# Where the path weights of a fused convolution and attention kernel are made: by copy, or block by block on three engines

## Chip, cores and metric

The kernel runs on one core of a Trainium2 chip. The metric is the device time of one execution in microseconds (us), the median of the runs. Engines: PE is TensorE, DVE VectorE, ACT ScalarE, POOL GpSimd, SP SyncE, which issues all DMAs here.

## What is computed

```python
# layer 0: x is 4 x 256 x 56 x 56, 32 paths of 4 channels
y = relu(bn(einsum('bchw,kc->bkhw', x, w1) + b1))            # 128 channels
y = relu(bn(grouped_conv3x3(y, w2) + b2))
y = einsum('bphxy,pch->bpcxy', y, w3) + b3                   # every path: 4 -> 256
y = relu(bn_paths(y, g3, be3))
x = bn(sum over paths(y) + x)
# layer 1: attention over the 3136 pixels of each image
q, k, v = Wq x, Wk x, Wv x
x = gamma * (v softmax(q^T k)^T) + x
```

## The kernel before

An image is cut into 7 chunks of 448 pixels; with 4 images that makes 28 chunks. Layer 0 runs in passes over them: first convolution, statistics, second convolution (27 matmuls a chunk, high and low halves of the fp32 values apart), normalisation, and a Gram product of the 128 channels from which the variance of every path follows without computing the paths. Then comes the path loop, then layer 1, which is two thirds of the span.

**The path loop.** For each chunk and each of the 32 paths TensorE multiplies path_w[:, p] (98 rows by 256 columns) with a staged block of the chunk (98 rows by 448 pixels). One path is one item: two matmuls into two of the eight PSUM banks, so that four items are in flight (slots). The 98 rows of a block of 8 paths are: 32 rows that meet y_hi (r = 0, weights ws_hi), 32 that meet y_lo (r = 1, ws_hi again), 32 that meet y_hi (r = 2, ws_lo), and two rows of ones that meet the bias, high and low. VectorE takes 22 items of a chunk and adds their ReLU to the chunk's sum (L1135). ScalarE takes 10, of the paths BY_ACT = 1, 4, 8, 11, 14, 17, 20, 24, 27, 30: it writes their ReLU into one of four buffers (relu_chunk, L852), and GpSimd adds these (sum_chunk, L731). The order of items is written out by period_items: the first chunk (c = 0) goes to VectorE alone for most paths, one after the other on one sum; its first items stand between ScalarE's items of chunk 1. So the first matmuls of the loop are, in order, paths 1 and 4 of chunk 1 (ScalarE), paths 0 and 1 of chunk 0 (VectorE), path 8 of chunk 1 (ScalarE), paths 2 and 3 of chunk 0. The fifth of these goes to the slot of the second. VectorE starts the sum of chunk 1 and of every later one only when GpSimd's ten adds of that chunk are in (it waits for pool_added).

**Ahead of the loop.** When the Gram product is done (gram_done), GpSimd sets the ones rows of all 16 staged blocks (16 memsets, L714, semaphore ones_rows). VectorE works out the scale of every path and output channel, w3 times it (tmp[3]), its halves ws_hi and ws_lo (L1093 to L1095, ws_ready), then the bias and its halves (L1098 to L1101, bias_ready). block_weights (L276) makes the block of weights of eight paths in one tensor_tensor: 32 partitions by 8 x 256, the scale row times the mask groups. VectorE makes r = 0 for all four blocks, GpSimd r = 2 for blocks 2 and 3, ScalarE r = 2 for paths 0 to 15, one path an instruction (L831). SyncE, in this order: waits for ones_rows, issues the 12 staging DMAs of chunk 0 (load_staged, L525, three a block) and x of chunks 0 and 1 (load_x, L530), waits for path_w_ready, copies r = 0 to r = 1 (L542, 1 MB), waits for bias_ready, copies the two bias rows (L547), and stages chunks 1 to 3. TensorE waits for everything of path_w at once, and before the first item of a chunk for its staged rows.

The helper link adds a wait for the instruction itself, so a linked instruction of VectorE starts when the one before has ended.

Of the kernel before, what the change touches and what calls it, by code (L numbers as in the profile page):

```python
# [13 lines left out]
F32 = mybir.dt.float32  # L14
F32R = mybir.dt.float32r
ALU = mybir.AluOpType
# [22 lines left out]
BROWS = PART // BLOCKS  # L39
KROWS = 3 * BROWS + 2  # L40
# [92 lines left out]
def conv_attention_kernel(nc, x, w1, b1, g1, be1, w2, b2, g2, be2, w3, b3, g3, be3, g4, be4,  # L133
# [137 lines left out]
    def sem(name):  # L271
        return nc.alloc_semaphore(name)
# [3 lines left out]
    def block_weights(engine, r, t, g):  # L276

        rows = slice(g * BROWS, (g + 1) * BROWS)
        return engine.tensor_tensor(  # L279
            path_w[r * BROWS:(r + 1) * BROWS, g * BPATHS:(g + 1) * BPATHS, :],  # L280
            t[rows, :].bitcast(F32).unsqueeze(1).to_broadcast([BROWS, BPATHS, CIN]),
            groups[rows, g * BROWS:(g + 1) * BROWS:HDIM].unsqueeze(2)
            .to_broadcast([BROWS, BPATHS, CIN]), ALU.mult)

# [86 lines left out]
    path_w_ready = sem("path_w_ready")  # L371
    path_w_low = sem("path_w_low")
# [100 lines left out]
    with nc.Block() as block:  # L473
# [3 lines left out]
        def _(sp):  # L477
# [51 lines left out]
            def load_x(j, b):  # L529
                sp.dma_start(x_again[b % 2][:, :, :], x_v[b][:, :, bass.ds(j * CHUNK, CHUNK)])\  # L530
                  .then_inc(x_again_in[b % 2], 16)
# [3 lines left out]
            sp.wait_ge(ones_rows, SUMS * BLOCKS)  # L535
            load_staged(0, 0)
            for b in range(2):
                load_x(0, b)


            sp.wait_ge(path_w_ready, 1)
            sp.dma_start(path_w[BROWS:2 * BROWS].bitcast(F32), path_w[0:BROWS].bitcast(F32))\  # L542
             .then_inc(path_rows_copied, 16)
            sp.wait_ge(bias_ready, 1)
            for r, t in ((0, bias_hi), (1, bias_lo)):
                row = 3 * BROWS + r
                sp.dma_start(path_w[row:row + 1, :, :].bitcast(F32), t[0:PART:HDIM, :].bitcast(F32))\  # L547
                  .then_inc(path_rows_copied, 16)

# [137 lines left out]
        def _(pool):  # L687
# [30 lines left out]
            for g in range(BLOCKS // 2, BLOCKS):  # L718
                block_weights(pool, 2, ws_lo, g).then_inc(path_w_low, 1)
# [52 lines left out]
        def _(act):  # L772
# [55 lines left out]
            for p in range(PATHS // 2):  # L828
                g = p // BPATHS
                rows = slice(g * BROWS, (g + 1) * BROWS)  # L830
                A(path_w[2 * BROWS:3 * BROWS, p, :], ws_lo[rows, :].bitcast(F32), ACT.Identity,  # L831
                  scale=groups[rows, p * HDIM:p * HDIM + 1]).then_inc(path_w_low, 1)
# [131 lines left out]
        def _(dve):  # L964
# [8 lines left out]
            def copy(dst, src):  # L973
                return dve.tensor_copy(dst, src)  # L974
# [86 lines left out]
            with dve.Fori(0, NCH) as j:  # L1061
                for b in range(BATCH):
# [30 lines left out]
            link(dve.tensor_tensor(tmp[3][:, :], w3_t[:, :], tmp[2][:, :], ALU.mult))  # L1093
            link(copy(ws_hi[:, :], tmp[3][:, :]))
            link(dve.tensor_tensor(ws_lo[:, :], tmp[3][:, :], ws_hi[:, :].bitcast(F32),  # L1095
                                   ALU.subtract))
            dve.sem_inc(ws_ready, 1)
# [5 lines left out]
            dve.sem_inc(bias_ready, 1)  # L1103

            for g in range(BLOCKS):
                link(block_weights(dve, 0, ws_hi, g))
            dve.sem_inc(path_w_ready, 1)
# [217 lines left out]
        def _(pe):  # L1325
# [111 lines left out]
            pe.wait_ge(path_w_ready, 1)  # L1437
            pe.wait_ge(path_w_low, PATHS // 2 + BLOCKS // 2)
            pe.wait_ge(path_rows_copied, 48)
# [7 lines left out]
            def period(like, turn=0):  # L1447

                for pos, item in enumerate(period_items(like)):
# [9 lines left out]
                    p, s = (BY_ACT if kind == "act" else by_dve)[i], 2 * (pos % PAIRRING)  # L1459
                    for k in range(HALVES):  # L1460
                        ins = mm(ps[:, s + k, 0:CHUNK], path_w[:, p, k * PART:(k + 1) * PART],
                                 staged[c % SUMS][p // BPATHS][:, :])
# [185 lines left out]
```

## Time and profile before

| | |
|---|---|
| median of 3 runs | 3018.52 us (3015.82 to 3021.6) |
| profiled execution | 3021.66 us, span 3019.9 us, mean granted clock 0.946 |
| busy share of the span | PE 92%, PEld 77%, DVE 75%, ACT 56%, POOL 48% |
| path loop, all matmuls of L1327 from staged | x1792, 555.3 us busy |
| VectorE, L1135 | x625, 631.6 us busy |
| GpSimd, L731 | x243, 513.5 us busy |
| last matmul of the path loop starts | 1008.9 us |

Times in the rows are us from the start of the span unless marked ns. A row of a timeline merges instructions of a kind that follow each other; behind it stands, in brackets, how long the engine had been idle before it, and what released it. SPq is the time that SyncE takes to issue a DMA, not the transfer. PEclk is the granted clock of TensorE, 1.00 for 2.4 GHz and 0.50 for 1.2 GHz.

### The profile page before, as it was taken

To read this page: it belongs to the slowest core of one execution; us is meant where nothing else is said; L and a number is where in the kernel's file an instruction comes from. 1 tells how busy PE (TensorE), PEld (TensorE's weight loads), DVE (VectorE), ACT (ScalarE), POOL (GpSimd) and SP (SyncE) were. 2 spreads that over 40 slices of the span, in tenths; PEclk is the share of its full clock that TensorE was granted. 3 is DMA by queue.
4 is the path that set the end of the run, shared out by engine and by line. 5 is a ranking of instruction groups with operands and counts; after the bars stand their busy time and mean duration, and the time that the engine had idled before them with its cause. 6 is when DMAs were issued, how large, how long until landed. Compare 5 with 4: busy or idle time off the path is not lost.

```text
span 3019.9 us, 47042 instructions
## 1 busy us (share of the span) xinstructions
PE 2769.8 (92%) x12817; PEld 2335.6 (77%) x12817; DVE 2276.2 (75%) x3383; ACT 1687.6 (56%) x3086; POOL 1462.7 (48%) x1000
## 2 busy tenths in 40 slices
PE   7996488888888699999999999999999999999997
PEld 3885355555555589998888998989999888999996
DVE  3417699999999658777767778775877776677777
ACT  4314245545545256666656666665666665666665
POOL 3000499999998014544433444551444443344445
PEclk9998688988888699999999999999999999999999
DMA  6000312222221411111142111123111114100000
GB/s 190 0 0 0 76 46 80 68 64 75 73 66 55 149 40 62 61 43 55 62 136 75 45 43 55 61 86 110 62 61 43 55 61 131 41 26 24 24 24 18
DMA packets 121033, 184.72 MB, mean 61 GB/s; under 512 B 22514, under 2 KB 110898, under 8 KB 120882
## 3 DMA queue, kind: packets, MB, share of 16 engines
q1 hardware_dynamic: 120914, 183.37, 19.4%
q8 instruction: 46, 0.75, 0.1%
q14 instruction: 73, 0.60, 0.1%
HBM read 111.57 MB, written 51.38 MB: 54 GB/s over the span
## 4 chain that ended last, share of the span: by engine, by line
PE 73%; issue 12%; DVE 10%; POOL 1%; ACT 1%; DMA 1%; SPq 1%; DVEq 1%; POOLq 0%; ACTq 0%
PE ps L1327 72%; DVE buf L1135 5%; DVE p_lo L1208 1%; POOL buf L731 1%; DVE p_f L1275 1%; DMA xq_lo<-lo_spill 1%; SPq L483 0%; PE ps L1552 0%; DVEq L1124 0%; ACT y_raw L814 0%; DVE path_w L279 0%; DMA x_ring<-in_x 0%; PE ps L1413 0%; DVE y_hi L974 0%; DVE y_lo L1070 0%
## 5 line engine op out<-in xcount | busy, mean ns | idle before, releaser
L758 POOL TENSOR_TENSOR p_sum<-p_f,p_sum 128x448 f32<-128x448 f32 (+1 forms) x644 | 761.9, 1183 | 677.0 <-DVE p_lo L1208 674.7
L1327 PE MATMUL ps<-staged,path_w 98*128 98x448 f32 x1792 | 555.3, 449 | 138.0 <-DVE buf L1135 95.9
L1135 DVE SCALAR_TENSOR_TENSOR buf<-ps,buf 128x896 f32<-128x896 f32 x625 | 631.6, 1086 | 22.4 <-issue 10.4
L1201 DVE TENSOR_TENSOR row_max<-ps,row_max 128x448 f32<-128x448 f32 (+1 forms) x644 | 399.6, 620 | 313.8 <-ACT scores L898 313.5
L1327 PEld LDWEIGHTS ps<-staged,path_w 98*128 98x128 f32 x1792 | 365.3, 226 | 327.8 <-DVE buf L1135 260.2
L925 ACT ACTIVATE p_hi<-p_f 128x448 fp32r<-128x448 f32 (+1 forms) x700 | 405.1, 579 | 334.1 <-PE ps L1327 329.6
L1208 DVE TENSOR_TENSOR p_lo<-p_f,p_hi 128x448 fp32r<-128x448 f32 (+1 forms) x700 | 542.8, 776 | 2.7 <-ACT p_hi L925 0.9
L1327 PE MATMUL ps<-p_hi,v_hi 128*128 128x448 f32 (+1 forms) x1400 | 524.1, 374 | 18.3 <-DVE p_lo L1208 17.5
L731 POOL TENSOR_TENSOR buf<-buf,buf 128x896 f32<-128x896 f32 x243 | 513.5, 2113 | 48.6 <-ACT buf L852 29.1
L1327 PE MATMUL ps<-xq_hi,t_hi 128*128 (+3 forms) x1400 | 529.2, 378 | 0.9 <-DVE v_lo L1173 0.9
L1327 PE MATMUL ps<-p_hi,v_lo 128*128 128x448 f32 (+1 forms) x1400 | 513.7, 367 | 0.0
L1327 PE MATMUL ps<-p_lo,v_hi 128*128 128x448 f32 (+1 forms) x1400 | 513.7, 367 | 0.0
L1327 PE MATMUL ps<-xq_lo,t_hi 128*128 (+3 forms) x1400 | 512.7, 366 | 0.0
L1327 PE MATMUL ps<-xq_hi,t_lo 128*128 (+3 forms) x1400 | 512.4, 366 | 0.0
L919 ACT ACTIVATE p_f<-p_f 128x448 f32<-128x448 f32 (+1 forms) x700 | 398.8, 570 | 135.4 <-DVE p_f L1275 126.2
L1275 DVE TENSOR_TENSOR p_f<-scores,ps 128x448 f32<-128x448 f32 (+1 forms) x700 | 424.1, 612 | 41.6 <-POOL p_sum L758 38.7
L898 ACT ACTIVATE scores<-ps 128x448 f32<-128x448 f32 (+1 forms) x700 | 377.6, 539 | 123.9 <-PE ps L1327 90.8
L852 ACT ACTIVATE buf<-ps 128x896 f32<-128x896 f32 x270 | 248.1, 919 | 328.8 <-PE ps L1327 326.0
L1327 PEld LDWEIGHTS ps<-p_hi,v_hi 128*128 128x128 f32 (+1 forms) x1400 | 263.6, 188 | 63.3 <-DVE p_lo L1208 36.8
L1327 PEld LDWEIGHTS ps<-xq_lo,t_hi 128*128 128x128 f32 (+1 forms) x1400 | 260.4, 186 | 32.1 <-issue 9.0
L1327 PEld LDWEIGHTS ps<-xq_hi,t_hi 128*128 128x128 f32 (+1 forms) x1400 | 260.3, 186 | 32.1 <-issue 5.4
L1327 PEld LDWEIGHTS ps<-p_hi,v_lo 128*128 128x128 f32 (+1 forms) x1400 | 264.0, 189 | 22.5
(177 smaller groups left out, 2754.0 us busy)
## 6 DMA issues: line engine op xcount, KB each, us to landing
xq_hi<-hi_spill SPq DMA_DIRECT2D x43, 448.0 KB, 4.0
xq_lo<-lo_spill SPq DMA_DIRECT2D x43, 448.0 KB, 4.6
x_ring<-in_x SPq DMA_DIRECT2D x28, 448.0 KB, 4.4
staged<-y_hi SPq DMA_DIRECT2D x224, 56.0 KB, 2.0
x_again<-in_x SPq DMA_DIRECT2D x28, 448.0 KB, 3.5
s_spill<-buf SPq DMA_DIRECT2D x28, 448.0 KB, 3.2
x_res<-s_spill SPq DMA_DIRECT2D x28, 448.0 KB, 4.2
out<-o_buf SPq DMA_DIRECT2D x28, 448.0 KB, 2.9
```

The lines of the kernel that those rows point to most:

```text
L731: pool.tensor_tensor(sums[b][:, :, :], act_out[(b * N_ACT + k) % ACTRING][:, :, :], (sums[b] if k else x_again[b % 2])[:, :, :], ALU.add). ...
L758: pool.tensor_tensor(p_sum[0:m, :], p_f[0:m, i % FRING], (p_f[0:m, 0] if i == 1 else p_sum[0:m, :]), ALU.add)\
L852: A(act_out[(b * N_ACT + k) % ACTRING][:, :, :], ps[:, s:s + 2, 0:CHUNK], ACT.Relu).then_inc(act_read, 1)
L898: A(scores[0:m, i], ps[0:m, i % SRING, 0:CHUNK], ACT.Copy).then_inc(s_evac, 1)
L919: A(p_f[0:m, i % FRING], p_f[0:m, i % FRING], ACT.Exp).then_inc(exp_done, 1)
L925: A(p_hi[0:m, i % PRING], p_f[0:m, i % FRING], ACT.Copy).then_inc(hi_done, 1)
L1135: dve.scalar_tensor_tensor(acc, ps[:, s:s + 2, 0:CHUNK], 0.0, acc if i or like else x_again[0][:, :, :], ALU.max, ALU.add).then_inc(dve_re ...
L1201: dve.tensor_tensor(row_max[0:m, :], ps[0:m, i % SRING, 0:CHUNK], scores[0:m, 0] if i == 1 else row_max[0:m, :], ALU.max)\
L1208: dve.tensor_tensor(p_lo[0:m, i % PRING], p_f[0:m, i % FRING], p_hi[0:m, i % PRING].bitcast(F32), ALU.subtract)\
L1275: dve.tensor_tensor(p_f[0:m, i % FRING], scores[0:m, i], ps[0:m, BANK_MAX, 0:CHUNK], ALU.subtract)\
L1327: return nc.tensor.matmul(out, lhsT, rhs, start=start, stop=stop)
```

## The change

SyncE no longer waits for ones_rows; TensorE does, before its first item. VectorE works out the bias and its halves first, then ws_hi and ws_lo, and makes r = 0 of block 0 only. The copy of r = 0 to r = 1 is gone, and so are the waits path_w_ready and path_w_low. GpSimd makes r = 2 of all four blocks, and behind that of blocks 1 to 3 the second half (paths 4 to 7 of the block) of r = 1. ScalarE makes r = 1 of block 0, and then for each of blocks 1 to 3 all of r = 0 and the first half of r = 1, a path an instruction, from ws_hi. SyncE issues x of chunk 0, waits for bias_ready, copies the bias rows, issues x of chunk 1 and goes on with the staging of chunk 1. TensorE waits at the first item for bias rows and VectorE's block, and at the first use of a block g for ScalarE's rows and GpSimd's pieces up to that block. Sizes, engines and order inside the path loop stay as they are.

```diff
--- before.py
+++ after.py
@@ -37,6 +37,7 @@
 BLOCKS = 4
 BPATHS = PATHS // BLOCKS
 BROWS = PART // BLOCKS
+HALF_BLOCK = BPATHS // 2
 KROWS = 3 * BROWS + 2
 PAIRRING = 4
 N_ACT = 10
@@ -273,14 +274,14 @@
     zero = tmp[5][:, 0:PART]
-    def block_weights(engine, r, t, g):
-
-        rows = slice(g * BROWS, (g + 1) * BROWS)
+    def block_weights(engine, r, t, g, first=0):
+
+        rows, n = slice(g * BROWS, (g + 1) * BROWS), BPATHS - first
         return engine.tensor_tensor(
-            path_w[r * BROWS:(r + 1) * BROWS, g * BPATHS:(g + 1) * BPATHS, :],
-            t[rows, :].bitcast(F32).unsqueeze(1).to_broadcast([BROWS, BPATHS, CIN]),
-            groups[rows, g * BROWS:(g + 1) * BROWS:HDIM].unsqueeze(2)
-            .to_broadcast([BROWS, BPATHS, CIN]), ALU.mult)
+            path_w[r * BROWS:(r + 1) * BROWS, g * BPATHS + first:(g + 1) * BPATHS, :],
+            t[rows, :].bitcast(F32).unsqueeze(1).to_broadcast([BROWS, n, CIN]),
+            groups[rows, g * BROWS + first * HDIM:(g + 1) * BROWS:HDIM].unsqueeze(2)
+            .to_broadcast([BROWS, n, CIN]), ALU.mult)
     def y2t_slot(b):
         return y2_t[:, b % 2]
@@ -368,8 +369,9 @@
     cov_ready = sem("cov_ready")
     wcov_done = sem("wcov_done")
     ws_ready = sem("ws_ready")
-    path_w_ready = sem("path_w_ready")
-    path_w_low = sem("path_w_low")
+    path_w_dve = sem("path_w_dve")
+    path_w_act = sem("path_w_act")
+    path_w_pool = sem("path_w_pool")
     path_rows_copied = sem("path_rows_copied")
     bias_ready = sem("bias_ready")
     ones_rows = sem("ones_rows")
@@ -532,20 +534,14 @@
             sp.wait_ge(y2_split, NALL)
             sp.wait_ge(gram_done, 1)
-            sp.wait_ge(ones_rows, SUMS * BLOCKS)
             load_staged(0, 0)
-            for b in range(2):
-                load_x(0, b)
-
-
-            sp.wait_ge(path_w_ready, 1)
-            sp.dma_start(path_w[BROWS:2 * BROWS].bitcast(F32), path_w[0:BROWS].bitcast(F32))\
-             .then_inc(path_rows_copied, 16)
+            load_x(0, 0)
             sp.wait_ge(bias_ready, 1)
             for r, t in ((0, bias_hi), (1, bias_lo)):
                 row = 3 * BROWS + r
                 sp.dma_start(path_w[row:row + 1, :, :].bitcast(F32), t[0:PART:HDIM, :].bitcast(F32))\
                   .then_inc(path_rows_copied, 16)
+            load_x(0, 1)
             for b in range(1, SUMS):
                 load_staged(0, b)
@@ -715,8 +711,11 @@
             pool.wait_ge(ws_ready, 1)
-            for g in range(BLOCKS // 2, BLOCKS):
-                block_weights(pool, 2, ws_lo, g).then_inc(path_w_low, 1)
+            for g in range(BLOCKS):
+                block_weights(pool, 2, ws_lo, g).then_inc(path_w_pool, 1)
+                if g:
+                    block_weights(pool, 1, ws_hi, g, HALF_BLOCK).then_inc(path_w_pool, 1)
+            pool.wait_ge(path_w_pool, 2 * BLOCKS - 1)
             def sum_chunk(j, b):
@@ -825,11 +824,19 @@
             act.wait_ge(ws_ready, 1)
-            for p in range(PATHS // 2):
+            def path_row(r, p):
                 g = p // BPATHS
                 rows = slice(g * BROWS, (g + 1) * BROWS)
-                A(path_w[2 * BROWS:3 * BROWS, p, :], ws_lo[rows, :].bitcast(F32), ACT.Identity,
-                  scale=groups[rows, p * HDIM:p * HDIM + 1]).then_inc(path_w_low, 1)
+                A(path_w[r * BROWS:(r + 1) * BROWS, p, :], ws_hi[rows, :].bitcast(F32), ACT.Identity,
+                  scale=groups[rows, p * HDIM:p * HDIM + 1]).then_inc(path_w_act, 1)
+
+            for p in range(BPATHS):
+                path_row(1, p)
+            for g in range(1, BLOCKS):
+                for p in range(BPATHS):
+                    path_row(0, g * BPATHS + p)
+                for p in range(HALF_BLOCK):
+                    path_row(1, g * BPATHS + p)
             def moment(c, slot, step):
@@ -1090,21 +1097,19 @@
             dve.wait_ge(sd_ready, 3)
             link(dve.reciprocal(tmp[1][:, :], tmp[2][:, :]))
             link(dve.tensor_tensor(tmp[2][:, :], tmp[1][:, :], g3_b[:, :], ALU.mult))
-            link(dve.tensor_tensor(tmp[3][:, :], w3_t[:, :], tmp[2][:, :], ALU.mult))
-            link(copy(ws_hi[:, :], tmp[3][:, :]))
-            link(dve.tensor_tensor(ws_lo[:, :], tmp[3][:, :], ws_hi[:, :].bitcast(F32),
-                                   ALU.subtract))
-            dve.sem_inc(ws_ready, 1)
             link(dve.tensor_tensor(tmp[4][:, :], tmp[5][:, :], tmp[2][:, :], ALU.mult))
             link(dve.tensor_tensor(tmp[5][:, :], tmp[4][:, :], be3_b[:, :], ALU.add))
             link(copy(bias_hi[:, :], tmp[5][:, :]))
             link(dve.tensor_tensor(bias_lo[:, :], tmp[5][:, :], bias_hi[:, :].bitcast(F32),
                                    ALU.subtract))
             dve.sem_inc(bias_ready, 1)
-
-            for g in range(BLOCKS):
-                link(block_weights(dve, 0, ws_hi, g))
-            dve.sem_inc(path_w_ready, 1)
+            link(dve.tensor_tensor(tmp[3][:, :], w3_t[:, :], tmp[2][:, :], ALU.mult))
+            link(copy(ws_hi[:, :], tmp[3][:, :]))
+            link(dve.tensor_tensor(ws_lo[:, :], tmp[3][:, :], ws_hi[:, :].bitcast(F32),
+                                   ALU.subtract))
+            dve.sem_inc(ws_ready, 1)
+
+            block_weights(dve, 0, ws_hi, 0).then_inc(path_w_dve, 1)
             def shift_by_first():
@@ -1434,9 +1439,18 @@
             mm(ps[:, 6, 0:CIN], groups[:, :], tmp[1][:, :]).then_inc(wcov_done, 1)
-            pe.wait_ge(path_w_ready, 1)
-            pe.wait_ge(path_w_low, PATHS // 2 + BLOCKS // 2)
-            pe.wait_ge(path_rows_copied, 48)
+            pe.wait_ge(ones_rows, SUMS * BLOCKS)
+            pe.wait_ge(path_rows_copied, 32)
+            pe.wait_ge(path_w_dve, 1)
+            made = set()
+
+            def block_made(g):
+
+                if g not in made:
+                    made.add(g)
+                    pe.wait_ge(path_w_act, BPATHS + g * (BPATHS + HALF_BLOCK))
+                    pe.wait_ge(path_w_pool, 1 + 2 * g)
+
             def read_out(item, ahead):
                 if item[0] == "act":
@@ -1457,6 +1471,7 @@
                         read_out(user, turn * BATCH)
                     by_dve = BY_DVE if c else list(range(PATHS))
                     p, s = (BY_ACT if kind == "act" else by_dve)[i], 2 * (pos % PAIRRING)
+                    block_made(p // BPATHS)
                     for k in range(HALVES):
                         ins = mm(ps[:, s + k, 0:CHUNK], path_w[:, p, k * PART:(k + 1) * PART],
                                  staged[c % SUMS][p // BPATHS][:, :])
```

## Rows read from the trace of the kernel before

**Rows 1.** The page: shares of the chain that ended last, by line.
```profile
PE ps L1327 72%; DVE buf L1135 5%; DVE p_lo L1208 1%; POOL buf L731 1%; DVE p_f L1275 1%; DMA xq_lo<-lo_spill 1%; SPq L483 0%; PE ps L1552 0%; DVEq L1124 0%; ACT y_raw L814 0%; DVE path_w L279 0%; DMA x_ring<-in_x 0%; PE ps L1413 0%; DVE y_hi L974 0%; DVE y_lo L1070 0%
```

**Rows 2.** Busy time by engine from 353 to 1009 us (us, PE, PEld, DVE, ACT, POOL, clock, DMA).
```profile
353.00:1009.00 656.00, 554.81 (x1792) 365.34 (x1792) 630.58 (x628) 318.16 (x486) 569.99 (x270) 0.85 0.23 65
```

**Rows 3.** Timeline before the loop: start, us, engine, line, operation, count, [idle before <- releaser].
```profile
313.07 6.83 POOL L714 MEMSET staged<- 2x448 f32 x16 [287.42 <-PE ps L1327]
...
319.97 0.42 DVE L1093 TENSOR_TENSOR tmp<-w_t,tmp 128x256 f32<-128x256 f32 x1
319.99 0.61 SPq L525 DMA_DIRECT2D staged<-y_hi  x1
320.43 0.29 DVE L974 CAST ws_hi<-tmp 128x256 fp32r<-128x256 f32 x1
...
320.75 0.42 DVE L1095 TENSOR_TENSOR ws_lo<-tmp,ws_hi 128x256 fp32r<-128x256 f32 x1
321.27 6.62 ACT L831 ACTIVATE path_w<-ws_lo,groups 32x256 fp32r<-32x256 f32 x16 [4.11 <-DVEq L1097]
...
321.32 7.37 POOL L279 TENSOR_TENSOR path_w<-ws_lo,groups 32x2048 fp32r<-32x2048 f32 x2 [1.42 <-DVEq L1097]
321.33 3.88 DVE L1098 TENSOR_TENSOR tmp<-tmp,tmp 128x256 f32<-128x256 f32 x1 [0.15 <-DVE ws_lo L1095]
...
327.61 1.10 SPq L530 DMA_DIRECT2D x_again<-in_x  x2
...
329.92 9.22 DVE L279 TENSOR_TENSOR path_w<-ws_hi,groups 32x2048 fp32r<-32x2048 f32 x4 [0.15 <-DVE bias_lo L1101]
339.22 0.53 SPq L542 DMA_DIRECT2D path_w<-path_w  x1
...
340.44 2.66 SPq L547 DMA_DIRECT2D path_w<-bias_lo  x1
343.14 1.99 SPq L525 DMA_DIRECT2D staged<-y_hi  x1
```

**Rows 4.** The same timeline where the path loop starts.
```profile
353.59 6.83 PE L1327 MATMUL ps<-staged,path_w 98*128 98x448 f32 x20 [37.41 <-DMA staged<-y_hi]
...
354.72 1.73 ACT L852 ACTIVATE buf<-ps 128x896 f32<-128x896 f32 x2 [26.82 <-PE ps L1327]
...
355.80 2.12 POOL L731 TENSOR_TENSOR buf<-buf,x_again 128x896 f32<-128x896 f32 x1 [27.11 <-ACT buf L852]
...
356.49 1.64 PEld L1327 LDWEIGHTS ps<-staged,path_w 98*128 98x128 f32 x6 [0.19 <-ACT buf L852]
...
361.65 0.92 ACT L852 ACTIVATE buf<-ps 128x896 f32<-128x896 f32 x1 [1.48 <-PE ps L1327]
```

**Rows 5.** DMA issues from 310 to 360 us: KB each, median us from issue to landing.
```profile
staged<-y_hi SPq DMA_DIRECT2D x25, 56.0 KB, 1.9
...
path_w<-bias_hi SPq DMA_DIRECT2D x1, 32.0 KB, 7.9
```

**Rows 6.** Line 279 by engine: ns min/median/max, first and last start.
```profile
L279 DVE TENSOR_TENSOR path_w<-ws_hi,groups x4: 2278/2280/2282, 329.9 to 336.9; 32x2048 fp32r<-32x2048 f32 x4
L279 POOL TENSOR_TENSOR path_w<-ws_lo,groups x2: 3612/3648/3683, 321.3 to 325.0; 32x2048 fp32r<-32x2048 f32 x2
```

**Rows 7.** Timeline of the loop's first chunks (columns as in rows 3).
```profile
369.36 14.15 DVE L1135 SCALAR_TENSOR_TENSOR buf<-ps,buf 128x896 f32<-128x896 f32 x12
...
376.25 2.11 POOL L731 TENSOR_TENSOR buf<-buf,buf 128x896 f32<-128x896 f32 x1 [0.29 <-ACT buf L852]
...
413.57 13.41 POOL L731 TENSOR_TENSOR buf<-buf,buf 128x896 f32<-128x896 f32 x6 [2.68 <-ACT buf L852]
```

**Rows 8.** Busy time from 372 to 378 us (columns as in rows 2).
```profile
372.00:378.00 6.00, 6.00 (x16) 4.66 (x16) 5.48 (x6) 2.13 (x3) 5.52 (x3) 0.50 0.00 0
```

**Rows 9.** The chain of waits where two turns of the loop begin: start, us, what.
```profile
609.45 2.41 issue
...
701.67 2.34 issue
```

## Prediction

> **What bounds the kernel now.** I read the page first. TensorE's matmuls carry most of the chain that ended last, in the attention part, which the change does not touch; VectorE's accumulation at L1135 is the next part of it [rows 1]. That is the path loop: from 353 to 1009 us VectorE is busy 630.6 of 656 us, and nothing in it is edited [rows 2]. So only the time at which the loop starts can move. Next I read the timeline ahead of it. The Gram product ends just before 313.07, where GpSimd starts 16 memsets of the ones rows (6.83 us). SyncE waits for all 16 and issues its first staging DMA at 319.99. VectorE has ws_lo at 320.75 + 0.42 and releases ScalarE and GpSimd at 321.27 and 321.32. Its two bias instructions, beside GpSimd's two weight blocks, then take 3.88 and about as much again, and its four blocks of path weights run from 329.92 for 9.22 us. After them SyncE issues the copy of the block (339.22), two bias copies (the second stalls for 2.66) and only then, from 343.14, the rows of chunk 1 [rows 3]. The first matmul of the loop is one of chunk 1: it starts at 353.59, after TensorE sat for 37.41 us, and what ended the wait is that staging DMA [rows 4]. The chain is therefore VectorE, the copy behind it, and 12 DMA issues behind the copy.
>
> **What is removed and moved.** (1) Staging of chunk 0 no longer waits for memsets: SyncE starts at about 313.1 instead of 319.99. Its 12 issues take 327.61 - 319.99 = 7.62 us [rows 3], so they end at 320.7; load_x(0,0), half of the 1.10 for two, at 321.3. (2) The bias arithmetic comes ahead of ws_hi and ws_lo, when GpSimd reads nothing in SBUF, so its two products should cost 0.42 like their neighbours instead of 3.88. By the starts in the same chain (319.97 to 320.43 for a product, then 0.32 for a conversion, and 0.12 for the extra semaphore step) the four instructions and bias_ready take 0.46 x 3 + 0.32 + 0.12 = 1.82 us. bias_ready falls at 321.8 and ws_ready moves from 321.24 to 323.1. That is a loss of 1.8 us for whoever makes weights. (3) The 1 MB copy goes, and so does SyncE's wait for VectorE's 9.22 us. SyncE issues the bias rows at 321.8 (two of about 0.6), load_x(0,1) 0.55, then chunk 1 from 323.6; the last of its 12 starts 7.0 later and lands 1.9 after that [rows 5]: 332.5. If both bias copies stall as before (2.66 instead of 0.58, and the 1.99 behind them instead of 0.6) it is 336.0. The bias copies landed in 7.9 us behind the copy, and even that would be 331 [rows 5]. Chunks 2 and 3 come behind chunk 1 as before and are issued as much earlier (323.6 against 343.14), so no later step on SyncE loses.
>
> **What is added.** ScalarE made 16 path rows in 6.62 us at 0.49 each, overlapped: a pitch of (6.62 - 0.49) / 15 = 0.409 [rows 3]. It now makes 8 + 3 x (8 + 4) = 44 of the same form: 0.49 + 43 x 0.409 = 18.1 us, from 323.1 to 341.2. Only then does it come to its first read of PSUM. GpSimd made two pieces of 2048 columns at 3.61 and 3.68 [rows 6]; it now makes four (r = 2) and three of 1024. The trace shows no half piece: between half and a whole, 1.83 to 3.65, I take 1.87, since the pitch of two whole ones (3.69) leaves little fixed cost. That is 4 x 3.69 + 3 x 1.9 = 20.5 us: 343.7. VectorE makes one block (2.28 us) at the same time as GpSimd's first piece. Who waits for whom is bounded by 0 and 2.28: L1098 stood 3.88 us beside a piece of 3.61, so it got its operands when that ended and needed 0.28; GpSimd's next piece was 0.07 longer. With a VectorE instruction of 2.28 in that gap I take 2.2 on GpSimd: 345.9. VectorE itself ends by 329.3, far ahead of need. The Trainium skill, page "SBUF — State Buffer", section "SBUF: two separate sides", calls the pair of ports that VectorE (two SBUF inputs) and GpSimd share an exclusive lock for a whole instruction, first come first served; by that rule the 2.2 stands, without it GpSimd is done at 343.7 and the saving is 0.5 us larger.
>
> **What is late next.** TensorE finds chunk 1 at 332.5 to 336 and block 0 made (ScalarE's 8 rows by 326.5, GpSimd's piece by 326.8, VectorE's by 329.3). It issues two items for ScalarE and two for VectorE and then needs slot 0 again: its fifth item waits for ScalarE's second read. Before, that read followed the first matmul by 1.13 (354.72) and the fifth item started at 356.49, at the end of two reads of together 1.73 [rows 4]. Now it is ScalarE's weights that hold the first read, at 341.2. Blocks 1 to 3 cost nothing by themselves: block 1 is whole at about 335 and used from 343; block 3 at 346 and used some 11 us after 343. From the fifth item on, all repeats with the shift 354.72 - 341.2 = **13.5 us**. VectorE's first chunk is a serial chain at 1.2 us an item, so that two of its items are already done helps nothing: the third comes after the fifth item, as before.
>
> GpSimd's first add would by this shift be due at 355.80 - 13.5 = 342.3 and comes at 346.0, 3.7 late. ScalarE has four buffers, so its fifth read needs the first add: 346.0 + 2.2 = 348.2, against 361.65 - 13.5 = 348.15 due [rows 4]. No loss there. GpSimd's ten adds of chunk 1 then end at 346.0 + 10 x 2.23 = 368.3. VectorE's first sum on chunk 1 waits for all ten; before they ended at 376.25 + 2.11 = 378.4 and VectorE came to it at 369.36 + 10 x 1.196 = 381.3, which is 367.8 now [rows 7]. Loss 0.5. GpSimd had 2.68 us of idle at 413.57 [rows 7], where the rest of its lateness ends. **Sum: 13.5 - 0.5 = 13.0 us.** Profiled execution: 3021.66 - 13.0 = 3008.7; it lies 3.1 above the median shown, so for the median 3018.52 - 13.0 = **3005.5**.
>
> **Rivals.** A: the makers of weights are slower than I price them, and less is won. If ScalarE's rows don't overlap, 44 x 0.49 = 21.6 gives a first read at 344.7: 10.0 saved, 3008.5. If half pieces on GpSimd cost a whole one, it is done at 345.9 + 3 x 1.75 = 351.2 and the adds of chunk 1 set the time: 13.0 - 5.3 = 7.7 saved, 3010.8. For it: 44 and 7 instructions now stand where 16 and 2 did. Against: the forms are the same, and ScalarE's pitch was measured beside GpSimd's pieces. Chance 0.13.
> B: the start comes earlier but the loop ends where it did, because something in its later turns, not VectorE, sets its pace: 3018.5. Against: VectorE is busy 96% of the loop [rows 2]. Chance 0.05.
> C, slower: the granted clock of TensorE. From 372 to 378 us it was 0.50 (1.2 GHz) and 16 matmuls took 6.00 us, 0.375 each [rows 8]; a chunk of 64 is then 24.0 us, against 92.2 / 4 = 23.05 for one in the loop, whose turns of four chunks begin 701.67 - 609.45 = 92.2 apart [rows 9]. There the clock changes between the levels and mostly suffices. If another start left it at the low level in all six turns of four chunks, TensorE would be the bound: 6 x (96.0 - 92.2) = 22.8 lost, 9.8 us slower in all, 3028.3. The point is 13.0 / 3.8 = 3.4 such turns. Against: busy shares within a turn don't change. Chance 0.03. The same clock in the first rows is worth 1 us either way: chunk 2 at the low level would lose 24.0 - 23.05.
> D: more than the forecast, since the low stretch of the clock around 372 falls elsewhere or GpSimd isn't held: 15 us or so, 3003.5. Chance 0.05.
>
> **How the numbers follow.** Forecast, 11 to 14.5 us saved: 0.74; A 0.13, B 0.05, C 0.03, D 0.05. The three runs of before spread over 5.8 us, so a median may be off by 2. The range reaches from D with that spread, 3001.5, to A's 7.7 saved, 3010.8; B, C and the tails are left out. A measurement of this kernel tells 0.2%, 6 us, from no change. Faster by more: forecast, D and nearly all of A, 0.90. Within: B and a rest of A, 0.07. Slower: C, 0.03.
>
> **What would show it.** ScalarE's path rows: 44 in about 18 us, ending at 341, and its first read right behind them. The fifth item of the loop starts at about 343, and its idle time ends on ScalarE, not on a DMA. SyncE's staging of chunk 0 begins at 313.1 and chunk 1 lands by 336. L1098's product takes 0.42. GpSimd's pieces end at 344 to 346, one of them 2 us longer. The loop's last matmul comes 13 us earlier, and what stands behind it is as long as before. I am wrong if chunk 1's rows land after 340, if half pieces cost a whole, or if the first turns of the loop lose what the start won.

## The result, and the profile after

| | before | after |
|---|---|---|
| median | 3020.06 us (4 runs, 3015.82 to 3025.55) | 2995.70 us (4 runs, 2992.58 to 2997.91) |
| span of the profiled execution | 3019.9 us | 2991.7 us |

The ratio is 0.9921, interval 0.9901 to 0.9941; measured once more beside other kernels it was 0.9924 (0.9911 to 0.9937). The change saves 24 us where 13 were forecast, and the range (down to 3001.5) doesn't hold the result. The direction was right and the size was not. A single run of this kernel can lie 5 us and more off its median, so where a variant below has one run, only its timeline is read closely.

The page of the changed kernel: its span, the chain by line, and the groups of VectorE and GpSimd in the path loop (L1140 was L1135, L730 was L731).

```profile
span 2991.7 us, 47074 instructions
...
PE ps L1332 73%; DVE buf L1140 5%; DVE p_lo L1213 1%; POOL buf L730 1%; DVE p_f L1280 1%; DMA x_ring<-in_x 1%; ACT path_w L830 1%; DMA xq_lo<-lo_spill 1%; SPq L485 0%; PE ps L1567 0%; DVEq L1129 0%; ACT y_raw L813 0%; PE ps L1418 0%; DVE y_hi L981 0%; DVE y_lo L1077 0%
...
L1140 DVE SCALAR_TENSOR_TENSOR buf<-ps,buf 128x896 f32<-128x896 f32 x625 | 631.6, 1083 | 17.1 <-PE ps L1332 13.0
```

The same row on the page of before:

```profile
L1135 DVE SCALAR_TENSOR_TENSOR buf<-ps,buf 128x896 f32<-128x896 f32 x625 | 631.6, 1086 | 22.4 <-issue 10.4
```

VectorE is busy in the loop exactly as long as before (631.6 us, x625). What changed is its idle time in front of these instructions: before it was 22.4 us, of them 10.4 put down to "issue", an engine that waits for nothing the profile shows. In the changed kernel "issue" is not in that row; 7.1 of its 17.1 us are one wait for TensorE before the third item, at the start. I come to this below.

The timeline of the changed kernel ahead of the loop and at its start, to be laid beside [rows 3, 4]:

```profile
312.89 6.81 POOL L710 MEMSET staged<- 2x448 f32 x16 [287.25 <-PE ps L1332]
312.92 0.61 SPq L527 DMA_DIRECT2D staged<-y_hi  x1
...
321.53 0.54 SPq L542 DMA_DIRECT2D path_w<-bias_hi  x1
...
322.91 18.37 ACT L830 ACTIVATE path_w<-ws_hi,groups 32x256 fp32r<-32x256 f32 x44 [5.93 <-DVEq L1110]
322.96 9.23 POOL L280 TENSOR_TENSOR path_w<-ws_lo,groups 32x2048 fp32r<-32x2048 f32 x2 [3.26 <-DVEq L1110]
322.97 5.74 DVE L280 TENSOR_TENSOR path_w<-ws_hi,groups 32x2048 fp32r<-32x2048 f32 x1 [0.15 <-DVE ws_lo L1108]
...
323.71 0.60 SPq L527 DMA_DIRECT2D staged<-y_hi  x1
...
332.27 1.90 POOL L280 TENSOR_TENSOR path_w<-ws_hi,groups 32x1024 fp32r<-32x1024 f32 x1
...
333.03 3.32 PE L1332 MATMUL ps<-staged,path_w 98*128 98x448 f32 x8 [17.02 <-ACT path_w L830]
...
341.31 1.73 ACT L859 ACTIVATE buf<-ps 128x896 f32<-128x896 f32 x2
...
343.08 6.11 PE L1332 MATMUL ps<-staged,path_w 98*128 98x448 f32 x18 [6.73 <-ACT buf L859]
...
344.98 7.07 DVE L1140 SCALAR_TENSOR_TENSOR buf<-ps,buf 128x896 f32<-128x896 f32 x6 [7.05 <-PE ps L1332]
...
345.56 2.12 POOL L730 TENSOR_TENSOR buf<-buf,x_again 128x896 f32<-128x896 f32 x1
```

This part went as worked out: staging at 312.92, 44 rows of ScalarE in 18.37 us with its first read right behind them at 341.31, the fifth item at 343.08 held by ScalarE, GpSimd's first add at 345.56. The row of the first matmul (333.03) names ScalarE's path rows, which run on until 341. The eight that block 0 needs were done by about 326.5, and the matmul starts 2.3 us after the twelfth issue for chunk 1 (330.69), where 2 us is what such a DMA takes to land: it waited for the staging. VectorE's third item starts at 344.98; before, it started at 358.60, as the chain of before shows:

```profile
358.60 1.10 DVE buf L1135
```

That is 13.6 us. The first statistics instruction behind the loop started at 1016.38 before and at 991.15 after: 25.2 us. So 11.6 us more were won inside the loop, and 3.0 behind it (28.2 in all between the two profiled executions). Most of the 3.0 goes with TensorE's clock. The busy time by engine in two stretches of the first attention stage, before and then after (us, PE, PEld, DVE, ACT, POOL, granted clock, DMA), with 301 matmuls each:

```profile
1108.50:1172.20 63.70, 63.66 (x301) 56.95 (x302) 47.61 (x78) 42.28 (x81) 27.77 (x24) 0.97 0.19 63
```

```profile
1082.00:1143.20 61.20, 61.14 (x301) 55.92 (x302) 47.63 (x79) 41.96 (x81) 27.84 (x24) 1.00 0.20 66
```

The same work takes 2.5 us more where the mean granted clock was 0.97, so at the lower level for a small part of the time. Such dips come in other places in other executions of either kernel: behind the loop the changed kernel took 2000.5 us in this trace and 2005.9 in a second one, the kernel before 2003.5. I take them for scatter and not for an effect of the change.

### The profile page after: what moved, and what is told of

Same layout as the page of the kernel before. It is cut to its first block, busy times and chain, and to the rows that moved or that the text cites. A ratio compares the mean times of both kernels' runs of the same rounds, so it can differ in the third digit from the quotient of the medians.

```text
span 2991.7 us, 47074 instructions
## 1 busy us (share of the span) xinstructions
PE 2769.1 (93%) x12817; PEld 2341.4 (78%) x12817; DVE 2269.2 (76%) x3380; ACT 1695.2 (57%) x3114; POOL 1476.3 (49%) x1005
## 4 chain that ended last, share of the span: by engine, by line
PE 74%; issue 11%; DVE 9%; ACT 2%; POOL 1%; DMA 1%; SPq 1%; DVEq 1%; POOLq 0%; ACTq 0%
PE ps L1332 73%; DVE buf L1140 5%; DVE p_lo L1213 1%; POOL buf L730 1%; DVE p_f L1280 1%; DMA x_ring<-in_x 1%; ACT path_w L830 1%; DMA xq_lo<-lo_spill 1%; SPq L485 0%; PE ps L1567 0%; DVEq L1129 0%; ACT y_raw L813 0%; PE ps L1418 0%; DVE y_hi L981 0%; DVE y_lo L1077 0%
## 5 line engine op out<-in xcount | busy, mean ns | idle before, releaser
L1140 DVE SCALAR_TENSOR_TENSOR buf<-ps,buf 128x896 f32<-128x896 f32 x625 | 631.6, 1083 | 17.1 <-PE ps L1332 13.0
L1332 PEld LDWEIGHTS ps<-staged,path_w 98*128 98x128 f32 x1792 | 372.7, 229 | 295.3 <-DVE buf L1140 237.7
L1332 PE MATMUL ps<-p_hi,v_hi 128*128 128x448 f32 (+1 forms) x1400 | 524.4, 375 | 17.5 <-DVE p_lo L1213 17.1
L730 POOL TENSOR_TENSOR buf<-buf,buf 128x896 f32<-128x896 f32 x243 | 513.1, 2112 | 33.9 <-ACT buf L859 14.4
```

Of the source, the lines that this page charges most:

```text
L730: pool.tensor_tensor(sums[b][:, :, :], act_out[(b * N_ACT + k) % ACTRING][:, :, :], (sums[b] if k else x_again[b % 2])[:, :, :], ALU.add). ...
L1140: dve.scalar_tensor_tensor(acc, ps[:, s:s + 2, 0:CHUNK], 0.0, acc if i or like else x_again[0][:, :, :], ALU.max, ALU.add).then_inc(dve_re ...
L1332: return nc.tensor.matmul(out, lhsT, rhs, start=start, stop=stop)
```

## Where 11.6 us in an unedited loop came from

Who waited for whom on VectorE from 450 to 985 us (us in total, times, longest), before and then after:

```profile
DVE buf L1135 <- issue: 10.4, 4, 2.7
DVE buf L1135 <- PE ps L1327: 3.8, 25, 0.2
DVE buf L1135 <- POOL buf L731: 2.5, 1, 2.5
```

```profile
DVE buf L1140 <- PE ps L1332: 4.9, 32, 0.2
```

Before, VectorE stood still five times for 2.5 to 2.7 us, 12.9 us in all (the one put down to GpSimd is of the same kind). In its timeline they stand at 519.91, 612.11, 704.26, 796.43 and 888.58, 92.2 us apart: at the start of every turn of the loop but the first. 65 items of VectorE stand ahead of the loop and 88 in a turn, and the first stall comes after 153: right behind the jump back.

```profile
606.36 3.09 DVE L1135 SCALAR_TENSOR_TENSOR buf<-ps,buf 128x896 f32<-128x896 f32 x3 [0.15 <-PE ps L1327]
612.11 6.13 DVE L1135 SCALAR_TENSOR_TENSOR buf<-ps,buf 128x896 f32<-128x896 f32 x6 [2.67 <-issue]
```

I had read this row's twin on the page and in [rows 9] as the pace of the loop. The loop's code is the same in both kernels; what differs is its place. The change takes three block_weights and one semaphore step out of VectorE's program ahead of it, so that the loop, 266 instructions long, lies at places 312 to 578 of the built program instead of 316 to 582. The theory F: the place decides whether the jump back finds its target at hand. The rival G: the loop is faster because it starts in another phase to GpSimd. Idle increments at the very start of VectorE's program, where it waits for TensorE anyway, move the loop, with all that stands behind it in VectorE's program, and leave the other engines' programs as they are:

```diff
+            for _ in range(12):
+                dve.sem_inc(spare_count, 1)
             dve.wait_ge(w1_turned, 1)
```

**12 increments in the kernel before.**

> The kernel before, with 12 semaphore increments that nobody waits for, put at the very start of VectorE's program, where it waits for the first transposes anyway. They move VectorE's path loop from places 316 to 582 of its program (counted in the built program) to places 328 to 594, and nothing else. Theory F (where the loop lies in VectorE's program decides whether each jump back to its top is a stall): the five stalls of 2.5 to 2.7 us at the starts of turns (612.11, 704.26 and so on in the trace of before) go, the turns begin some 89.5 us apart instead of 92.2, and the kernel takes 3020 - 12.5 = 3007.5 us. Theory G (the loop became faster in the changed kernel because it started earlier and GpSimd lagged, in another phase): nothing changes, 3020 us, with the stalls in place. The Trainium skill, page 'Runtime: NRT & Kernel Launch', section 'Instruction fetch mechanics', says that a taken branch to a target outside the two blocks of instructions that are held forces a fetch before execution goes on; by that rule F holds.

Measured: 3008.63 us, ratio to before 0.9959 (0.9944 to 0.9973). The kernel before gains 12 us (3020.76 us beside it) by twelve instructions that do nothing. In the waits of its VectorE from 330 to 1110 us no "issue" is left in front of the loop's instructions:

```profile
DVE buf L1138 <- PE ps L1330: 22.9, 35, 17.1
```

**4 increments in the changed kernel.**

> The changed kernel, with 4 such increments at the start of VectorE's program: its path loop goes from places 312 to 578 back to 316 to 582, where it lay before the change. F: five stalls of about 2.6 us come back at the turns' starts, the turns are 92.2 us apart, 2996 + 12.5 = 3008.5 us, which is 0.4% below before: the part of the gain that my prediction had worked out. G: as the changed kernel, 2996 us and turns of 89.5.

**12 increments in the changed kernel.**

> The changed kernel, with 12 such increments, its path loop at places 324 to 590. F: beyond the edge again, the loop fits and there is no stall: 2996 us, turns of 89.5. If added instructions cost by themselves, or shift something else that later loops need, it is slower than a_pad4: above 3008 us. G: 2996 us; G and F part in a_pad4 and in the one of before, not here.

Measured: 3003.04 us for 4 (0.9951, 0.9935 to 0.9967) and 3018.90 us for 12 (0.9997, 0.9986 to 1.0008). The first took the gain back as F expects, though its median lies 5 us below the forecast (runs from 3002.6 to 3012.5). The second is a miss of F as I had put it: I had taken 12 increments to be beyond the edge, and they made the stalls twice as long and cost the whole gain of the change. The turn starts of VectorE's timeline, with 4 and with 12:

```profile
508.94 6.13 DVE L1143 SCALAR_TENSOR_TENSOR buf<-ps,buf 128x896 f32<-128x896 f32 x6 [2.45 <-issue]
```

```profile
510.63 5.13 DVE L1143 SCALAR_TENSOR_TENSOR buf<-ps,buf 128x896 f32<-128x896 f32 x5 [4.95 <-issue]
```

G falls with the first two kernels: each starts its loop as its parent does, in the same phase to GpSimd, at another place, and the stalls go in one and come back in the other. F needed a mend, F2: two stretches of program are needed behind the jump, and the second is fetched in time only if enough items lie before the edge. From 316 three items (3 us) lie there, from 324 hardly one. In between both fetches should show, apart:

**8 increments in the changed kernel.**

> The changed kernel with 8 idle increments at the start of VectorE's program: path loop at places 320 to 586, between a_pad4 (316, stalls of 2.4 us a turn) and a_pad12 (324, stalls of 4.5 to 5.0). Theory F2: what is held is two blocks of instructions with an edge just behind place 578 + 3, so that the loop touches three blocks when it begins at 316 to 326. The jump back then fetches the block with the loop's top (2.4 us), and the next block right behind it must be fetched too; how much of that second fetch shows is set by the items that lie before the edge: three items (3 us) from 316, next to none from 324. From 320 some one and a half items lie before it, so each turn should show 2.4 us at its start and about 1 us more a few items later, 3.4 in all; five turns 17 us; 2995.7 + 17 = 3012.7. Rival (the stall is one fetch of a length that depends on chance or on the chip): 2.4 or 4.8 as one gap, 3008 or 3019.

Measured: 3010.41 us (0.9965, 0.9949 to 0.9981). At each turn:

```profile
596.10 3.09 DVE L1143 SCALAR_TENSOR_TENSOR buf<-ps,buf 128x896 f32<-128x896 f32 x3
600.72 1.09 DVE L1143 SCALAR_TENSOR_TENSOR buf<-ps,buf 128x896 f32<-128x896 f32 x1 [1.53 <-POOL buf L731]
604.04 5.13 DVE L1143 SCALAR_TENSOR_TENSOR buf<-ps,buf 128x896 f32<-128x896 f32 x5 [2.23 <-issue]
```

Two gaps, one item apart, 3.8 us together against 3.4 expected. That rules out the rival, one gap. But F2 had the larger part (2.4) first and about 1 behind it, and it came the other way round: 1.3 to 1.5 us first, then 1.9 to 2.2. How the two fetches share the time is therefore not shown. The time from VectorE's third item to the first statistics instruction behind the loop, from the timelines of all kernels (those of the next section too, but for the one with rows of ScalarE between its reads: at place 312 it took 652.3 us without such a stall, 5.3 of them waits for TensorE and GpSimd in its first chunks):

| place of the loop | kernels | loop, us | idle at a turn's start, us |
|---|---|---|---|
| 312 | changed, twice; with the memsets waited for; with weights first | 646.2, 647.5; 648.1; 646.1 | none |
| 316 | before; with the bias first; with staging alone; changed + 4 | 657.8; 660.2; 655.5; 657.2 | 2.4 to 3.4 |
| 320 | changed + 8 | 663.6 | 1.3 to 1.5 and 1.9 to 2.2 |
| 324 | changed + 12 | 670.2 | 4.5 to 5.0 |
| 328 | before + 12 | 645.9 | none |
| 330 | new split, below | 646.7 | none |

At one place the kernels lie within 2 us (312) and 5 us (316) of each other; between a place with stalls and one without lie 7 to 24. So the loop's length goes by its place, not by which kernel it stands in.

The trace also shows what moves at the stalls. One of its DMA queues is named "instruction". Its packets are of 8 KB here, and these are its packets, MB and share from 450 to 985 us, before and then after:

```profile
q14 instruction: 30, 0.25, 0.2%
```

```profile
q14 instruction: 5, 0.04, 0.0%
```

That is five packets more for each of the five stalls. The queue moved 30 in every kernel with the loop at 316, 320 or 324, and 5 in every one at 312, 328 or 330. In the kernel before, two of the five packets come within 0.5 us of 609.45, where a stall begins. The Trainium skill, page "Runtime: NRT & Kernel Launch", section "Instruction fetch mechanics", says that an engine's instruction store holds two blocks of 256 instructions, filled in sequence, and that a taken branch to a block that isn't held is a stall. By that, as an estimate, a loop of 266 instructions touches three blocks from only about 10 of every 256 places; the runs have 316, 320 and 324 inside and 312 and 328 outside, so the trace agrees. That VectorE stands still because it waits for these packets is an inference from the places, the packets and this page: no row names the wait.

## The start of the loop, part by part

**Staging not behind the memsets, alone in the kernel before** (the wait for ones_rows moved from SyncE to TensorE):

> The kernel before with one part of the change: TensorE waits for the memsets instead of SyncE. Chunk 0 is staged from 313 on, but chunk 1, which the loop's first matmul needs, stands behind the copy of the path weights, which waits for VectorE's blocks until 339.1. The first matmul stays at 353.6, VectorE's loop at place 316 keeps its stalls of 2.6 us: 3020 to 3022, no change. Rival (the staging is part of the chain): 7 us less, 3013.

Measured: 3017.87 us beside 3018.89, no difference. The first matmul waits as long, and for the same DMA:

```profile
354.51 5.83 PE L1326 MATMUL ps<-staged,path_w 98*128 98x448 f32 x17 [37.40 <-DMA staged<-y_hi]
```

**The bias first, alone in the kernel before** (the two groups of five lines, weights and bias, change places):

> The kernel before with one part of the change: the bias arithmetic ahead of the scaled weights. VectorE's loop stays at places 316 to 582, so the stalls stay. VectorE's four blocks start at 323.0 instead of 329.92. Theory L (VectorE's block and GpSimd's piece take turns, each whole): both hold the ports for 9.1 + 7.2 us in all, and VectorE's last block ends between 335.6 (it keeps its turn) and 339.4 (GpSimd's second piece goes in between), against 339.1 before; the loop's first matmul comes 0 to 3.5 us earlier, at 350 to 353.6, total 3016.5 to 3020. Rival (they share without waiting): VectorE's blocks are 2.3 each from the start, end at 332.2, the loop starts 7 us earlier, 3013.

Measured: 3024.90 us in its one run, above the range; the first statistics instruction behind the loop comes 3.2 us later than before. 0.8 of that had passed when the Gram product ended, and the other 2.4 lie inside the loop (660.2 against 657.8), for no cause that I found. At the loop's start nothing was won:

```profile
323.92 16.00 DVE L279 TENSOR_TENSOR path_w<-ws_hi,groups 32x2048 fp32r<-32x2048 f32 x4 [0.15 <-DVE ws_lo L1101]
...
340.00 0.53 SPq L542 DMA_DIRECT2D path_w<-path_w  x1
```

By instruction (ns, min/median/max), in the same run:

```profile
L279 DVE TENSOR_TENSOR path_w<-ws_hi,groups x4: 2278/3936/5744, 323.9 to 337.6; 32x2048 fp32r<-32x2048 f32 x4
L279 POOL TENSOR_TENSOR path_w<-ws_lo,groups x2: 3612/4581/5550, 323.9 to 327.6; 32x2048 fp32r<-32x2048 f32 x2
```

The four blocks, 9.22 us alone [rows 3], take 16.00: what the bias products no longer lose beside GpSimd, the blocks lose in their place. 4 x 2.28 plus two pieces of 3.6 is 16.3, and single instructions grew by about the length of one of the other engine (a block from 2.28 to 5.74, a piece from 3.61 to 5.55). They took turns, each whole, and the rival without waiting is out.

**Staging behind the memsets again, in the changed kernel** (SyncE waits for ones_rows as before):

> The changed kernel with one part undone: SyncE waits for the 16 memsets again before it stages chunk 0. Staging starts at 319.8 instead of 312.9, and the rows of chunk 1 land at 339 instead of 332.6. By my working ScalarE's first read is held to 341.3 by its 44 rows, and the two items before it take 1.1 us from 339: nothing is lost, VectorE's third item is at 345.0 as in the changed kernel, total as that, 2995.7. Rival (the staging was what mattered): the loop starts 6 us later and the total is 3002.

Measured: 2990.11 us in one run; VectorE's third item at 345.17, with a Gram product 0.2 later, so nothing is lost. The first matmul comes at 339.76 instead of 333.03 and uses up the slack (its row names ScalarE as in the changed kernel, and again it follows the twelfth issue for chunk 1, at 337.42, by 2.3 us). ScalarE's first read stands where it stood:

```profile
339.76 3.33 PE L1333 MATMUL ps<-staged,path_w 98*128 98x448 f32 x8 [23.57 <-ACT path_w L831]
```

```profile
341.49 1.73 ACT L860 ACTIVATE buf<-ps 128x896 f32<-128x896 f32 x2
```

That the total lies 5.6 us below the forecast is the attention part, 1995.1 us in this execution against 2000.5; in stretches of 100 us its granted clock is 1.00 but for the first and the last.

**Weights first again, in the changed kernel:**

> The changed kernel with one part undone: scaled weights first, then the bias. ws_ready is 1.8 us earlier, so ScalarE's rows end at 339.5; but the two bias products stand behind GpSimd's pieces again, bias_ready falls at 329.9 instead of 321.5, and SyncE lands chunk 1 at about 340.7, which sets the first matmul; ScalarE's first read is at 341.8 instead of 341.3. Total 0 to 0.5 above the changed kernel, 2996. Rival (bias first is a plain loss of 1.8 us): the first read at 339.5, 2994.

Measured: 3003.32 us in one run; the first read of ScalarE is at 346.31, with a Gram product 1.0 earlier. I had the mechanism and half its price: not two of the bias instructions stand behind GpSimd's pieces, but all four.

```profile
320.19 3.88 DVE L1105 TENSOR_TENSOR tmp<-tmp,tmp 128x256 f32<-128x256 f32 x1 [0.15 <-DVE ws_lo L1102]
324.11 3.72 DVE L1106 TENSOR_TENSOR tmp<-tmp,be_b 128x256 f32<-128x256 f32 x1
327.87 1.87 DVE L981 CAST bias_hi<-tmp 128x256 fp32r<-128x256 f32 x1
329.77 3.78 DVE L1108 TENSOR_TENSOR bias_lo<-tmp,bias_hi 128x256 fp32r<-128x256 f32 x1
333.71 3.75 DVE L280 TENSOR_TENSOR path_w<-ws_hi,groups 32x2048 fp32r<-32x2048 f32 x1 [0.15 <-DVE bias_lo L1108]
```

bias_ready falls 3.7 us later than I had worked out. The first matmul comes at 345.19 instead of after 340.7, and TensorE's wait ends on the DMA that stages chunk 1 (its waits from 322 to 346 us):

```profile
PE ps L1332 <- DMA staged<-y_hi: 30.1, 1, 30.1
```

Where GpSimd makes seven pieces the order is worth 6 us; where it makes two it is worth nothing.

**ScalarE's rows of block 3 between its reads, in the changed kernel:**

```diff
-            for g in range(1, BLOCKS):
+            for g in range(1, BLOCKS - 1):
...
                       ACT.Relu).then_inc(act_read, 1)
+                    if isinstance(n, int) and n == 1 and 1 <= k <= 6:
+                        for _ in range(2):
+                            path_row(*late_rows.pop(0))
```

> The changed kernel, but ScalarE makes the 12 rows of block 3 only behind its second to seventh reads of PSUM, two rows each. ScalarE is then free for its first read at 336.4 instead of 341.3. Theory P (GpSimd, whose weights end at 345.5, is the limit right behind ScalarE): ScalarE's fifth read waits for GpSimd's first add until 347.7, VectorE comes to the second chunk at 368.0 as before, held by GpSimd's ten adds; total as the changed kernel within 1 us, 2995.7. Rival S (only ScalarE holds the start): everything is 4.9 us earlier, 2990.8, VectorE at the second chunk at 363.1.

Measured: 3000.21 us in one run, and in the timeline what P says: the first read at 336.55, the fifth held for 4.58 us by GpSimd's first add, VectorE's second chunk at 368.21. The total is not within 1 us of the changed kernel's 2995.7 as P has it: it is 4.5 above, and behind the loop this execution took 5.3 us more than the changed kernel's first trace (2005.8 against 2000.5).

```profile
336.55 1.73 ACT L861 ACTIVATE buf<-ps 128x896 f32<-128x896 f32 x2
...
348.01 0.92 ACT L861 ACTIVATE buf<-ps 128x896 f32<-128x896 f32 x1 [4.58 <-POOL buf L730]
```

```profile
368.21 5.14 DVE L1145 SCALAR_TENSOR_TENSOR buf<-ps,buf 128x896 f32<-128x896 f32 x5 [2.44 <-POOL buf L730]
```

**A new split.** GpSimd is the slowest maker (3.6 us a block against 2.28 on VectorE) and blocks VectorE while it works, and VectorE is idle from 328.7 to 335.6.

```diff
+            for r, t, g in ((0, ws_hi, 0), (2, ws_lo, 0), (0, ws_hi, 1), (2, ws_lo, 1),
+                            (0, ws_hi, 2)):
+                block_weights(dve, r, t, g).then_inc(path_w_dve, 1)
...
+            pool.wait_ge(path_w_dve, 5)
+            block_weights(pool, 2, ws_lo, 3).then_inc(path_w_pool, 1)
```

> A new split that follows from the runs so far. VectorE makes five whole blocks one after the other (r = 0 and 2 of blocks 0 and 1, r = 0 of block 2) while GpSimd does nothing; GpSimd waits for them and makes one (r = 2 of block 3); ScalarE makes 32 rows (r = 1 of blocks 0 to 2, r = 2 of block 2), takes its first two reads of PSUM, and makes the 16 rows left of block 3 between its reads. 14 idle increments put VectorE's path loop at place 330, where it doesn't stall. Expected: VectorE's blocks 2.28 each, done at 334.4; GpSimd's piece 334.5 to 338.1, first add at 338.2; ScalarE's first read at 336.1 instead of 341.3; VectorE's third item at 339.8 and the second chunk at 362.8 instead of 368.0. Total 5.2 below the changed kernel: 2990.5. Rival: the rows between the reads hold ScalarE up, its reads come up to a row late each and TensorE's slots with them; half the gain goes, 2993. Rival 2: GpSimd is still the limit (as in a_late_act), 2995.7.

> The changed kernel once more, beside the new split on the same chip: 2995.7, ratio to before 0.992, VectorE's third item at 345.0, second chunk at 368.0, no stall at the turns of the path loop.

Measured: 2985.20 us (4 runs, 2984.49 to 2986.77), ratio to before 0.9890 (0.9876 to 0.9904); the changed kernel beside it 2996.69 (6 runs), 0.9924 (0.9911 to 0.9937). The new split is 11 us faster than the changed kernel, where 5 were expected.

```profile
323.55 2.28 DVE L280 TENSOR_TENSOR path_w<-ws_hi,groups 32x2048 fp32r<-32x2048 f32 x1 [0.15 <-DVE ws_lo L1110]
...
332.80 2.28 DVE L280 TENSOR_TENSOR path_w<-ws_hi,groups 32x2048 fp32r<-32x2048 f32 x1
335.16 3.62 POOL L280 TENSOR_TENSOR path_w<-ws_lo,groups 32x2048 fp32r<-32x2048 f32 x1 [14.88 <-DVE path_w L280]
...
336.73 1.73 ACT L856 ACTIVATE buf<-ps 128x896 f32<-128x896 f32 x2
...
340.41 24.92 DVE L1144 SCALAR_TENSOR_TENSOR buf<-ps,buf 128x896 f32<-128x896 f32 x21 [2.04 <-PE ps L1336]
```

Alone, each of VectorE's blocks takes 2.28 us. The third item is at 340.41 with a Gram product 0.6 later than in the changed kernel: 5.1 us won, as expected. The statistics behind the loop come at 987.14 against 992.38 for the changed kernel beside it, and the rest of the difference lies in the attention part, 1995.7 us against 2005.9 to the end of the span, and 2000.5 in the changed kernel's first profile. In stretches of 100 us its granted clock is 1.00 throughout but for the first and the last; the changed kernel beside it has two at 0.98 between them. The kernel with the memsets waited for took 1995.1 us there without any of the new split, so such a short attention part needs no cause in the split. Why all four of its runs fell so low stays open; I put only the 5 us down to the split.

## Why the prediction was wrong, by its own steps

- **SyncE, the order of VectorE, the copy.** In the changed kernel's trace: staging at 312.92 (313.1 worked out), ws_ready at 322.9 (323.1), chunk 1 from 323.71 (323.6), first matmul at 333.03 (332.5 to 336). Right. Staging ahead of the memsets, the first thing removed, was worth nothing by itself in either kernel: in the changed one it made 6.7 us of slack.
- **ScalarE, 44 rows in 18.1 us, first read at 341.2.** 18.37 and 341.31. Right; with the staging undone the start didn't move, so it is ScalarE and not SyncE that sets it.
- **GpSimd, half pieces at 1.87, 2.2 us lost to VectorE's block, first add at 346.0.** 1.90, one piece of 5.55 instead of 3.61, and 345.56. Right. a_late_act shows that it is the next limit.
- **"From the fifth item on, all repeats with the shift ... 13.5 us", 0.5 lost at chunk 1.** 13.6, and VectorE waited 0.41 us for GpSimd at 368.01:

```profile
368.01 2.09 DVE L1140 SCALAR_TENSOR_TENSOR buf<-ps,buf 128x896 f32<-128x896 f32 x2 [0.41 <-POOL buf L730]
```

- **The step that failed is the first one: VectorE's path loop, "and nothing in it is edited [rows 2]. So only the time at which the loop starts can move", and with it the sum, which has no term for the loop.** The loop had five stalls of 2.5 to 2.7 us that hung on its place in VectorE's program, and taking four instructions out ahead of it removed them: 657.8 us to 646.2. The two parts, measured: 13.6 us ahead of the third item, where the sum has 13.5, and 11.6 inside the loop, where it has a loss of 0.5; together 25.2 in the traces, against 24.4 between the medians. No rival held it. D looked the same way (3003.5) for other causes, the clock or GpSimd, and for 2 us only. "VectorE is busy 630.6 of 656 us" was taken to mean that the loop had nothing to give; half of the 25.4 us left over were these stalls. The hint stood in the trace: the turn of 92.2 us, from which I worked out rival C, contains a wait of VectorE for "issue", and the page names it in VectorE's own row.
- **Rivals.** A, B and C did not occur: the rows overlap, half pieces cost half, the loop's end moved, and the clock in the loop did not sink to its lower level throughout.

## What to carry to other kernels

An "issue" wait that comes back at the same place of every turn of a loop is worth a look before anything else. Here, with a loop of 266 instructions, four instructions more or fewer ahead of it on its own engine moved the time by as much as the edit that was meant, and idle instructions put it back where it costs nothing. The packets of the queue "instruction" tell such a stall from others. Read a small gain or loss against such a shift before it is put down to the edit; a control with the loop's place held shows which it is. Two engines that take turns at SBUF, as VectorE and GpSimd did with these products, gain nothing by working at the same time: give the work to the faster one, and the slower one what is needed last.

## What the runs showed of the hardware that I had not expected

- The same loop on VectorE, 266 instructions, took 645.9 to 670.2 us by its place in the program alone, with edges between 312 and 316 and between 324 and 328; near the upper edge the stall doubles (4.5 to 5.0 us a turn). The queue "instruction" moved 30 packets from 450 to 985 us where it stalled and 5 where it did not.
- A conversion on VectorE with a single SBUF input, 128 x 256 (0.29 us alone), took 1.87 us beside a half piece of GpSimd, so it waits there too.
- Profiled executions differ by dips of TensorE's clock in the attention part, 2.5 us for one at a granted clock of 0.97 over 64 us. That these make the spread of 5 to 10 us between the runs of one kernel is likely, not shown.
